# Cross attention on one core: the output product with operands split into high and low parts

## The diff under test

The output product becomes three matmuls for each half of the contraction, with the weights and the attended values both split. ScalarE copies the high part of the attended values, and VectorE, at the start of its slot, subtracts it from PSUM to get the low part. The output weights now pass through the splitting of chunks (15 instead of 14, and chunk 5 whole instead of 256 of its 384 columns) and are no longer loaded into `w1_plain`. The queries stay as they were.

```diff
-L1_PLAIN = (L1_Q, L1_O)
-L1_SPLIT = tuple((t, max((L1_K - t * L1_CHUNK) if t == 1 else (L1_W0 - t * L1_CHUNK) if t == 5 else 0, 0))
-                 for t in range(TILES) if t not in (0, 4))
+L1_PLAIN = L1_Q
+L1_SPLIT = tuple((t, max((L1_K - t * L1_CHUNK) if t == 1 else 0, 0))
+                 for t in range(1, TILES))
...
-        k1w, v1w = (wmat(w1h, w1l, at, KC, D) for at in (L1_K, L1_V))
-        q1w, o1w = (w1_plain[:, at:at + KC * D].rearrange("p (k n) -> p k n", k=KC) for at in L1_PLAIN)
+        k1w, v1w, o1w = (wmat(w1h, w1l, at, KC, D) for at in (L1_K, L1_V, L1_O))
+        q1w = w1_plain[:, L1_PLAIN:L1_PLAIN + KC * D].rearrange("p (k n) -> p k n", k=KC)
...
-                    for at in L1_PLAIN:
-                        t, n = at // L1_CHUNK, KC * D - L1_CHUNK
-                        load(w1_plain[:, at:at + L1_CHUNK], A["w_l1"][t], S2["weights_in"])
-                        load(w1_plain[:, at + L1_CHUNK:at + KC * D], A["w_l1"][t + 1][:, 0:n], S2["weights_in"])
+                    load(w1_plain[:, 0:L1_CHUNK], A["w_l1"][0], S2["weights_in"])
+                    load(w1_plain[:, L1_CHUNK:KC * D], A["w_l1"][1][:, 0:KC * D - L1_CHUNK], S2["weights_in"])
...
-            def attended_in2(t):
+            def attended_hi2(t):
                 act.wait_ge(S2["cnT_psum"], t + 1)
                 if t >= 2:
                     act.wait_ge(S2["o_psum"], t - 1)
-                nc.scalar.activation(aT_plain[:, t % 2, :], PS[:, X_T, D:2 * D], ACT.Copy).then_inc(S2["cnT_in"], 1)
+                    act.wait_ge(S2["cnT_lo"], t - 1)
+                nc.scalar.activation(aTh[:, t % 2, :], PS[:, X_T, D:2 * D], ACT.Copy).then_inc(S2["cnT_hi"], 1)
...
+            def attended_lo2(t):
+                dve.wait_ge(S2["cnT_hi"], t + 1)
+                if t >= 2:
+                    dve.wait_ge(S2["o_psum"], t - 1)
+                nc.vector.tensor_tensor(aTl[:, t % 2, :], PS[:, X_T, D:2 * D], aTh[:, t % 2, :].bitcast(F32),
+                                        ALU.subtract).then_inc(S2["cnT_lo"], 1)
...
             def slot2(s):
                 entered, leaving, past, done = s.tile(4), s.tile(-4), s.tile(-1), s.tile(-6)
+                if tile := s.tile(-3):
+                    attended_lo2(tile[0])
                 if tile := s.tile(0):
                     clip(tile[0])
...
                 nc.tensor.matmul(PS[:, X_O, 0:D], ones_r[:, :], bias_r[:, :], start=True, stop=False)
-                pe.wait_ge(S2["cnT_in"], t + 1)
+                pe.wait_ge(S2["cnT_lo"], t + 1)
                 for c in range(KC):
-                    last = nc.tensor.matmul(PS[:, X_O, 0:D], aT_plain[:, t % 2, c * P:(c + 1) * P], o1w[:, c, :],
-                                            start=False, stop=c == KC - 1)
+                    last = product(PS[:, X_O, 0:D], aT(t % 2, c), [w[:, c, :] for w in o1w], False, c == KC - 1)
                 last.then_inc(S2["o_psum"], 1)
```

More of the change, by code:

```diff
@@ L162, in build @@
         xT_plain = nc.alloc_sbuf_tensor_at("xT_plain", [P, 2 * D], F32, offset=ar_at)
-        aT_plain = nc.alloc_sbuf_tensor_at("aT_plain", [P, 2 * D], F32, offset=ar_at + 4 * 1024)
         ar = sb("arena_r", [P, ARENA_R], F32R)
@@ L293, in build @@
         downs = [w[2] for w in (wfh, wfl)]
-        k1w, v1w = (wmat(w1h, w1l, at, KC, D) for at in (L1_K, L1_V))
-        q1w, o1w = (w1_plain[:, at:at + KC * D].rearrange("p (k n) -> p k n", k=KC) for at in L1_PLAIN)
+        k1w, v1w, o1w = (wmat(w1h, w1l, at, KC, D) for at in (L1_K, L1_V, L1_O))
+        q1w = w1_plain[:, L1_PLAIN:L1_PLAIN + KC * D].rearrange("p (k n) -> p k n", k=KC)
         xT_plain = xT_plain[:, :].rearrange("p (c t) -> p c t", c=KC)
-        aT_plain = aT_plain[:, :].rearrange("p (r n) -> p r n", r=2)
         m0w = wmat(w1h, w1l, L1_W0, KC, FF)
@@ L490, in build @@
             "ctx_lo", "zeroed", "zeroed_dve", "q_psum", "k_psum", "v_psum", "q_ready", "kb_ready", "vb_ready", "scores_psum", "clipped", "probs", "pv_psum",
-            "sums", "cn_ready", "cnT_psum", "cnT_in", "weights_in", "o_psum", "delta", "x_moments", "d_moments",
+            "sums", "cn_ready", "cnT_psum", "cnT_hi", "cnT_lo", "weights_in", "o_psum", "delta", "x_moments", "d_moments",
             "shifted", "normed", "scaled", "beta")}
@@ L1098, in slot2 @@
                 if tile := s.tile(-3):
-                    attended_in2(tile[0])
+                    attended_hi2(tile[0])
                 if tile := s.tile(3):
@@ L2130, in pair_queries @@
                 else:
-                    pe.wait_ge(S2["weights_in"], 16 * 4)
+                    pe.wait_ge(S2["weights_in"], 16 * 2)
                 for m in range(KC):
@@ L2144, in normed_T @@
                 if t >= 6:
-                    pe.wait_ge(S2["cnT_in"], t - 5)
+                    pe.wait_ge(S2["cnT_lo"], t - 5)
                 for c in range(KC):
@@ L2229, in attended_T2 @@
                 if t >= 1:
-                    pe.wait_ge(S2["cnT_in"], t)
+                    pe.wait_ge(S2["cnT_lo"], t)
                 for c in range(KC):
```

## The computation

```python
x = x + _L0_xattn_ref(_layernorm(x), ctx_2048, ...)      # linear attention, gated
x = x + _L0_ffn_ref(_layernorm(x), ...)                  # 8 experts, top 2, and a shared one
x = x + _L1_xattn_ref(_layernorm(x), ctx_2048, mask, ...)
x = x + _L1_ffn_ref(_layernorm(x), ...)                  # 256 -> 1024 -> 256, GELU

def _L1_xattn_ref(hs, at, attention_mask, Wq, bq, Wk, bk, Wv, bv, Wo, bo, ln_gamma, ln_beta, residual_scale):
    q, k, v = proj(hs, Wq, bq), proj(at, Wk, bk), proj(at, Wv, bv)
    probs = softmax(clip(where(attend, clip(q @ k.T / 4, -50, 50), -10000), -50, 50))
    probs = probs / (probs.sum(-1, keepdims=True) + 1e-08)
    delta = (probs @ v) @ Wo.T + bo
    return layernorm(residual_scale * delta) * ln_gamma + ln_beta
```

## The kernel as it stood

| | |
|---|---|
| time, median of 3 runs | 429.28 us (428.33 to 429.62) |
| the profiled execution | 431.98 us, span 429.9 us |
| busy, share of the span | PE 90%, PE weight loads 80%, DVE 67%, ACT 57%, POOL 50% |
| granted TensorE clock, mean | 0.962 |
| the output product (L2245) | 64 matmul records in 16 tiles, mean 379 ns, 284.3 to 361.8 us |
| chain that ended last, by engine | PE 52%, DVE 12%, issue 11%, POOL 8%, ACT 7%, DMA 5% |

### One profiled run, no edit

How to read it: one execution, slowest core, us unless ns; L and a number is a source line. 1 busy time by engine, 2 the same in 40 slices (tenths; PEclk the granted TensorE clock), 3 DMA queues, 4 the chain that set the end, 5 groups by cost and what they waited for, 6 DMA issues and landing times.

```text
span 429.9 us, 10054 instructions
## 1 busy us (share of the span) xinstructions
PE 386.6 (90%) x3270; PEld 342.7 (80%) x3270; DVE 288.6 (67%) x841; ACT 246.1 (57%) x561; POOL 216.2 (50%) x369
## 2 busy tenths in 40 slices
PE   7998998998999997998889978889989899889995
PEld 6777886886788887898789978677768698789994
DVE  5778887788788676644444798778778764755532
ACT  4666765565444321556666777767767675544540
POOL 4566553588476550414223665677886754421100
PEclk8999999799899998999899989999999979999999
DMA  7741222022511246276684431121110000000101
GB/s 250 212 143 49 72 60 73 27 94 74 169 51 63 86 161 189 77 238 207 192 267 145 138 117 54 46 59 47 51 40 2 2 2 0 26 25 27 50 26 49
DMA packets 32339, 39.31 MB, mean 91 GB/s; under 512 B 4385, under 2 KB 29474, under 8 KB 32290
## 3 DMA queue, kind: packets, MB, share of 16 engines
q1 hardware_dynamic: 29218, 30.29, 22.8%
q0 software_dynamic: 3072, 8.39, 5.8%
HBM read 25.03 MB, written 13.63 MB: 90 GB/s over the span
## 4 chain that ended last, share of the span: by engine, by line
PE 52%; DVE 12%; issue 11%; POOL 8%; ACT 7%; DMA 5%; SPq 3%; another core or an unknown queue 2%; ACTq 0%; POOLq 0%; DVEq 0%
PE PS L2205 7%; PE PS L327 7%; PE PS L2191 7%; PE PS L329 6%; PE PS L328 6%; DMA raw<-in_w_l 4%; PE PS L2263 2%; PE PS L2245 2%; SPq L501 2%; PE PS L2134 2%; PE PS L2221 2%; PE PS L1929 2%; PE PS L2026 1%; POOL rj L741 1%
## 5 line engine op out<-in xcount | busy, mean ns | idle before, releaser
L327 PE MATMUL PS<-wfh,arena_r 128*128 x120 | 36.4, 304 | 4.2 <-DVE arena_f L1547 2.7
L327 PE MATMUL PS<-w0h,arena_r 128*128 128x256 f32 (+1 forms) x96 | 36.1, 376 | 1.0 <-ACT arena_f L882 0.8
L2191 PE MATMUL PS<-arena_r,w1h 128*128 128x256 f32 x128 | 32.6, 295 | 4.5 <-ACT arena_r L1067 4.5
L328 PE MATMUL PS<-wfl,arena_r 128*128 x120 | 34.5, 287 | 0.0
L329 PE MATMUL PS<-wfh,arena_r 128*128 x120 | 34.0, 284 | 0.0
L1057 ACT ACTIVATE arena_f<-PS,cols 128x256 f16<-128x256 f32 x64 | 26.8, 472 | 10.4 <-PE PS L2191 7.8
L473 POOL TENSOR_TENSOR w1l<-raw,w1h 128x384 fp32r<-128x384 f32 (+1 forms) x14 | 12.6, 902 | 39.7 <-ACT w1h L459 39.6
L328 PE MATMUL PS<-w0l,arena_r 128*128 128x256 f32 (+1 forms) x96 | 32.1, 335 | 0.0
L329 PE MATMUL PS<-w0h,arena_r 128*128 128x256 f32 (+1 forms) x96 | 32.1, 335 | 0.0
L2191 PE MATMUL PS<-arena_r,w1l 128*128 128x256 f32 x128 | 31.4, 285 | 0.0
L686 POOL DMA_INDIRECT xs_rows<-rows_early,posi x24 | 25.0, 1042 | 11.6 <-issue 6.4
(11 more groups left out here) (302 smaller groups left out, 1382.0 us busy)
## 6 DMA issues: line engine op xcount, KB each, us to landing
arena_f<-xs_rows SPq DMA_DIRECT2D x40, 128.0 KB, 2.4
ys_rows<-raw SPq DMA_DIRECT2D x20, 256.0 KB, 2.3
raw<-in_w_ffn SPq DMA_DIRECT2D x16, 241.0 KB, 2.9
raw<-in_w_l SPq DMA_DIRECT2D x12, 192.0 KB, 3.1
ctx_raw<-in_ctxT SPq DMA_DIRECT2D x16, 128.0 KB
out<-arena_f SPq DMA_DIRECT2D x8, 256.0 KB, 2.1
raw<-in_w_l SPq DMA_DIRECT2D x5, 256.0 KB, 3.9
x<-in_x SPq DMA_DIRECT2D x1, 1280.0 KB, 6.3
```

Of the source, the lines that this page charges most:

```text
L327: nc.tensor.matmul(out_ap, lh, rh, start=first, stop=False)
L328: nc.tensor.matmul(out_ap, lh, rl, start=False, stop=False)
L2191: last = nc.tensor.matmul(PS[:, M_H[n // 2], (n % 2) * D:(n % 2 + 1) * D], m0w[w][:, c, n * P:(n + 1) * P], mX[g % 2][:, c, :], start=c + ...
```

## A guess before measuring

Limits were taken to alternate: weight chunks before 230 us, GpSimd about 298 to 320 us, mostly TensorE to 362 us. Terms -1.3 + 0.5 - 0.4 = -1.2 us gave 428.1 us, range 425.3 to 431.2 us.

## On the chip

Slower: a run takes 1.4% more time than it did.

The change made the kernel slower: 434.75 us, median of 10 runs (431.43 to 438.32), against 428.81 us before (425.68 to 431.07, 10 runs on the same chip). The ratio is 1.0136, with a 95% interval of 1.0096 to 1.0176. Measured a second time, unaltered, it was 1.0100 (1.0045 to 1.0156). Medians are of all timed runs, while the ratios leave out slow runs, more than 1.5% above a kernel's fastest.

What follows compares the result with a forecast made beforehand.

Steps and rivals of the forecast that it cites:

- Six split passes cost 0.72 us against 0.86 us for the plain product: Output product on TensorE's chain: six split passes replace four plain ones, saving 0.14 us per tile.
- The 1.3 us to be saved over nine tiles: Output product: about -1.3 us, from some nine of sixteen tiles where TensorE is the chain; the others hide.
- A subtraction costs VectorE about 0.42 us a tile: VectorE, ahead of the clipping: each tile adds one 128x256 subtraction from PSUM, about 0.42 us.
- Most of that is absorbed: Gather stretch: VectorE's 0.60 us wait for ScalarE's delta absorbs most; one tile near 287 to 297 us charged, +0.5 us.
- The extra weight chunk and the two loads fewer net to -0.4 us: Expert blocks: extra chunk splitting costs at least +0.4 us, nearer one where chunks come late; net about -0.4 us.
- The 1.2 us taken back for two dropped loads: Ahead of the 4.74 us wait for a chunk: two direct loads (256 KB) go away, 1.2 us taken back.
- The strongest way to end slower: Around 318 to 328 us VectorE becomes the pace; ten slots each lose 0.3 us; about 432 us; slower 0.25.

## Looking back

### Why the prediction was wrong

The prediction was 428.1 us in a range of 425.3 to 431.2 us; the kernel took 434.75 us. The main cause of the slowdown is the new subtraction at the head of VectorE's slot, where it waits for ScalarE's high copy and holds up the clipping: with the subtraction taken out and the product's passes and the weights left as in the change, the ratio to the kernel before fell from 1.0136 and 1.0100 (two measurements) to 1.0005 (0.9965 to 1.0045).

- *Six split passes cost 0.72 us against 0.86 us for the plain product.* The cost is right: 0.71 us. (The "four passes" of the plain product are four records of two matmuls; its 0.86 us is measured and stands.) The 1.3 us to be saved over nine tiles did not come, and not only because of the subtraction: with it taken out, the intervals at full clock summed to 64.95 us against 65.10 us before, and from the last weighted values to the first output product of the last layer it took 4.03 us against 4.33 us. That is 0.45 us, so this term failed too, by about 0.9 us as far as these stretches show; why the saving came in so few slots is not shown.
- *A subtraction costs VectorE about 0.42 us a tile.* Right: the median was 0.418 us.
- *Most of that is absorbed, since VectorE soon waits for ScalarE's delta anyway; one tile is charged, +0.5 us.* This is the step that failed first. It counted VectorE's idle time as free wherever it lay in the slot. But the subtraction waits for ScalarE's copy, which comes behind the exponential, the normalised delta and the normed tile in ScalarE's order; in the first trace VectorE idled 6.9 us in six such waits. The clipping came after it, where it had waited for scores and not for ScalarE's copy. From first to last scores the slots took 78.01 and 78.03 us in two traces, against 75.76 us before; 0.4 us of the second goes with a low clock. So about 2 us stand in place of 0.5.
- *The extra weight chunk and the two loads fewer net to -0.4 us.* Not resolved: with the weights alone changed the ratio was 1.0018 (0.998 to 1.0055). The 1.2 us taken back for two dropped loads rests on no run. Their 256 KB came back with the added chunk and the grown one: the queue moved 30.29 MB in both kernels. The wait behind them was 4.26 us against 4.74 us, and the length of the expert blocks wanders by more than that.
- *The strongest way to end slower: VectorE becomes the pace with the subtraction, which also waits for ScalarE's copy, about 432 us.* This came closest, with the wait for the copy named and too little weight (0.25 for slower, and 432 us against 434.75). But its place and its pace were off: about 318 us, where VectorE was to run short, the slots of tiles 10 and 11 took 10.73 us against 10.66 us before. The loss lay mostly near 296 us and behind 324 us, and came with VectorE standing idle for the copy.

Wait and work were told apart in the traces. With work of the same size, but on constants and so without the wait, the intervals outside a stretch of low clock summed to 65.07 us (before 65.10, changed 67.28). With the wait and only 8 of 256 columns to subtract they summed to 66.31 us, 0.4 us of that from the clock. With the clipping put ahead of the subtraction they summed to 65.97 us. So in these slots the work hides in VectorE's idle time when it may run early; behind the wait it cannot. The times of these three kernels are too close to tell them apart: their ratios to the kernel before were 1.0026, 1.0039 and 1.0038, each with an interval of about 0.4% to either side.

A second thing may have made one slot longer. At about 295.9 us the delayed multiplication by gamma overlapped GpSimd's work (timeline of the changed kernel):

```profile
295.23 0.95 POOL L721 DMA_INDIRECT raw<-ys_rows,posy  x1 [0.30 <-issue]
...
295.91 1.33 DVE L1704 TENSOR_TENSOR arena_f<-arena_f,rows 128x256 f32<-128x256 f32 x1
296.21 0.74 POOL L746 TENSOR_TENSOR x<-x,rows 128x256 f32<-128x256 f32 x1
```

It took 1.33 us where its median is 0.393 us, and ended 0.29 us after GpSimd's addition; in the second trace of the change it took 1.26 us and again ended 0.29 us after it. The Trainium skill (SBUF — State Buffer, SBUF: two separate sides) has a VectorE operation with two SBUF inputs and a GpSimd operation that reads SBUF share a lock that is exclusive: the one that starts first has it for its whole instruction, and the other blocks. The trace agrees in that VectorE's operation ended after GpSimd's in both traces. It does not show who held the lock: VectorE's operation is recorded as starting 0.30 us before GpSimd's addition, though behind the gather that GpSimd had begun at 295.23 us.

That slot took 6.66 and 6.64 us against 5.65 us before and 6.04 us without the subtraction. Against before that is 1.0 us of the slots' loss, and the multiplication, 0.94 and 0.87 us above its median, lies on the chain there. In that slot it took 0.39 us before, with the subtraction left out, with work on constants and with the clipping first, but 0.89 us with the wait and 8 columns. So up to 0.9 us of the slots' 2.2 us may have come by way of this overlap, in kernels where VectorE's slot began late behind the wait. This is argued from the traces and was not tried by itself.

A third loss lies behind the last scores, in the second trace of the change as well. TensorE's last transposition waited for the subtraction, which in VectorE's order comes behind work for the last layer (timeline, the changed kernel and the kernel before):

```profile
353.07 0.41 PE L2238 MATMUL PS<-ident,arena_f 128*128 128x128 f32 x2 [1.45 <-DVE arena_r L1699]
```

```profile
355.17 0.44 PE L2232 MATMUL PS<-ident,arena_f 128*128 128x128 f32 x2
```

From the last weighted values to the first output product of the last layer it took 5.07 and 5.06 us with the change, 4.33 us before and 4.03 us without the subtraction. It took 5.08 us with the clipping first and 5.17 us with the work on constants: those kernels lost 0.7 to 0.8 us here too.

What stays open is the size. The slots and the stretch behind them show 3.0 us in one trace and 2.6 us in the other; the medians differ by 5.9 us in one measurement and 3.7 us in the other. The remainder is not located. Each trace is one execution: the first scores came at 262.61 and 264.96 us with the change and at 266.62 us before. In both traces of the change a group of hidden products of the last layer ran partly at the lower clock and took 5.4 us against 3.9 us before, but it took 5.4 us as well without the subtraction and with the weights alone. The mean granted clock of the executions does not settle it: it was 0.971 with the change and 0.974 before, but 0.970 without the subtraction, where no time was lost.

### What to carry to other kernels

An engine's idle time is usable only by work that may run when the idle time comes. Ask of every new operation what it waits for and what stands behind it in the same engine's order: 0.4 us ahead of a critical operation, tied to the end of another engine's queue, cost about 2 us over the slots, while work of the same length without the tie cost nothing there. Ask it at the end of the loop too, where the order changes: behind the last scores the same operation, with the tie or without, held TensorE back by 0.7 to 0.8 us. And where executions of a kernel spread over several microseconds, compare repeating stretches of two traces, not their spans.

### What the runs showed of the hardware

A gap in TensorE's work was followed by a fall of its granted clock from 1.00 (2.4 GHz) to the lower level of 1.2 GHz. It was seen with the subtraction left out, and at the same slot with work that doesn't wait, where TensorE stood idle for 1.16 and 1.41 us ahead of a transposition; in the kernel before it was idle there for 0.37 us and in the changed one for 0.54 us, and the clock stayed at 1.00. Not every such gap was followed by a fall: one of 1.11 us ahead of 271.75 us in the kernel before was not. Windows of 2 us of the kernel without the subtraction (window, length, busy time of PE, PEld, DVE, ACT and POOL, granted clock):

```profile
318.00:320.00 2.00, 0.88 (x20) 0.60 (x16) 1.30 (x3) 0.83 (x3) 1.90 (x5) 1.00 0.04 8
320.00:322.00 2.00, 1.96 (x9) 1.74 (x9) 1.62 (x7) 2.00 (x5) 0.73 (x2) 0.62 0.01 4
322.00:324.00 2.00, 2.00 (x18) 1.78 (x16) 0.80 (x5) 0.41 (x3) 1.51 (x5) 0.53 0.00 0
324.00:326.00 2.00, 2.00 (x14) 1.45 (x10) 1.82 (x4) 0.88 (x2) 1.26 (x2) 1.00 0.00 0
```

TensorE was busy for 0.88 us of the 2 us before the clock fell, and for nearly all of the time until it rose. The two slots took 12.17 us here and 12.32 us with the work that doesn't wait, against 10.66 us in the kernel before, at 1.00: a difference of 1.5 and 1.7 us, nearly the size of the effect that was sought.
